# A decoder block on one core: the unread TensorE products of the dispatch taken out, nine others put at the end of the experts

**Profiler page.** One profiled execution on the slowest core, in us unless ns is written; L12 is line 12 of the kernel. 1 busy time (PEld: TensorE's weight loads), 2 busy tenths in 40 slices (PEclk: granted clock), 3 DMA queues, 4 the chain that ended last, 5 costly groups with the idle time before them and its releaser, 6 DMA issues.

```text
span 1408.8 us, 25227 instructions
## 1 busy us (share of the span) xinstructions
PE 1328.3 (94%) x9853; PEld 999.4 (71%) x9853; DVE 1090.9 (77%) x1627; ACT 726.7 (52%) x1377; POOL 721.5 (51%) x1009
## 2 busy tenths in 40 slices
PE   9765699999999999999999999999999988999898
PEld 5444577777777787878686868686868675877665
DVE  1459999888888888888888888979797865255557
ACT  1353465555565646464646464656565543435455
POOL 0524456555565656464646474747474753340434
PEclk7877899999999999999999999999999999999999
DMA  9451212121212121212122222222221340021412
GB/s 370 165 187 35 81 45 74 53 73 54 72 54 72 53 72 53 73 54 76 58 71 68 61 69 64 69 57 73 55 69 47 87 143 17 15 61 47 152 39 84
DMA packets 57021, 109.85 MB, mean 78 GB/s; under 512 B 9422, under 2 KB 37574, under 8 KB 55750
## 3 DMA queue, kind: packets, MB, share of 16 engines
q1 hardware_dynamic: 39814, 61.64, 14.4%
q0 software_dynamic: 14848, 41.96, 10.2%
q10 hardware_dynamic: 2240, 4.63, 0.9%
HBM read 98.24 MB, written 9.95 MB: 77 GB/s over the span
## 4 chain that ended last, share of the span: by engine, by line
PE 84%; DVE 9%; issue 2%; POOL 2%; DMA 1%; ACT 1%; SPq 1%; POOLq 0%; DVEq 0%; ACTq 0%
PE side_bank L379 49%; PE score_bank L379 31%; DVE cand_val L1112 2%; DVE cand_idx L1113 2%; PE score_bank L732 2%; DVE x_sum L1136 1%; POOL v_rows L1330 1%; PE side_bank L732 1%; POOL exp L1359 1%; DMA sc_in<-shared_compress 1%; DVE dispatchedT L1268 1%; PE side_bank L530 0%; PE score_bank L588 0%; DMA shared_compress<-xT_by_step 0%; DVE pos_onehot L1123 0%
## 5 line engine op out<-in xcount | busy, mean ns | idle before, releaser
L877 ACT COPY score_row<-score_bank 128x512 f32<-128x512 f32 x512 | 298.7, 588 | 174.3 <-PE score_bank L379 100.1
L1112 DVE MAX8 cand_val<-score_row 128x8 f32<-128x2048 f32 x128 | 292.2, 2283 | 103.4 <-ACT score_row L877 103.4
L1330 POOL DMA_INDIRECT v_rows<-in_V,top_idx x256 | 248.1, 969 | 188.6 <-DVE top_idx L1126 106.3
L1359 POOL TENSOR_SCALAR exp<-exp,exp_bound 128x256 f32<-128x256 f32 x512 | 243.0, 490 | 125.9 <-ACT exp L889 125.3
L1113 DVE FIND_INDEX8 cand_idx<-cand_val,score_row 128x8 uint32<-128x2048 f32 x128 | 292.5, 2285 | 0.0
L379 PE MATMUL score_bank<-keysT_hi,qT_hi 128*128 128x512 f32 x512 | 218.6, 427 | 30.7 <-ACT score_row L877 29.6
L379 PE MATMUL score_bank<-keysT_lo,qT_hi 128*128 128x512 f32 x512 | 205.3, 401 | 0.0
L379 PE MATMUL score_bank<-keysT_hi,qT_lo 128*128 128x512 f32 x512 | 205.1, 401 | 0.0
L889 ACT ACTIVATE exp<-side_bank 128x512 f32<-128x512 f32 x256 | 139.0, 595 | 86.8 <-PE side_bank L379 86.8
L379 PEld LDWEIGHTS score_bank<-keysT_hi,qT_hi 128*128 128x128 f32 x512 | 98.2, 192 | 69.4 <-ACT score_row L877 34.5
L379 PE MATMUL side_bank<-qT_heads,kT 64*128 64x256 f32 x1024 | 145.2, 402 | 0.0
(11 more groups left out here) (200 smaller groups left out, 2296.5 us busy)
## 6 DMA issues: line engine op xcount, KB each, us to landing
kT<-den_scratch SPq DMA_DIRECT2D x62, 256.0 KB, 3.9
f_quads<-in_f POOLq DMA_DIRECT2D x32, 256.0 KB, 3.6
comp_then_wqkv_raw<-in_comp SPq DMA_DIRECT2D x6, 1024.0 KB, 18.2
xT_by_step<-in_xTs SPq DMA_DIRECT2D x4, 1024.0 KB, 9.3
keysT_raw<-in_KmT ACTq DMA_DIRECT2D x8, 512.0 KB, 13.4
xT_in<-in_xT SPq DMA_DIRECT2D x16, 256.0 KB, 3.8
x_sum<-in_x SPq DMA_DIRECT2D x32, 128.0 KB, 2.1
ctxT_in<-in_ctxT SPq DMA_DIRECT2D x16, 256.0 KB, 4.6
```

What stands on the lines that cost most here:

```text
L877: nc.scalar.copy(srow[n // PER % 2][:, i * CB:(i + 1) * CB], scb[n % 3]).then_inc(sem("score_evac"), 1)
L1112: own(nc.vector.max(cv[:, tile, cs], srow[g % 2][:, :]))
L1330: pool.indirect_dma_start(out=vg[:, k, :], out_offset=None, in_=V_rows, in_offset=bass.IndirectOffsetOnAxis(ap=i8[:, tile, k:k + 1], axis=0))\
L1359: last = nc.gpsimd.tensor_scalar(ex[i % NEX][:, k, :], ex[i % NEX][:, k, :], ub[:, k, c:c + 1], E_LO, ALU.min, ALU.max)
```

**Timings so far.**

| | us |
|---|---|
| median of 3 runs (lowest, highest) | 1410.86 (1408.49, 1416.77) |
| the profiled execution, its own time | 1410.62 |
| span of its trace | 1408.8 |
| PE busy | 1328.3 (94% of the span) |
| DVE busy | 1090.9 (77%) |
| ACT busy | 726.7 (52%) |
| mean granted clock of TensorE | 0.969 |

**Reference program.**

```python
x = _layernorm(x + _L0_attn_ref(...), axis=-1)      # top-8 rows out of 8192 keys
x = _layernorm(x + _L0_xattn_ref(...), axis=-1)     # cross attention, 16 heads
x = _layernorm(x + _L0_ffn_ref(...), axis=-1)

def _L0_ffn_ref(x, controller, f1, bias, f2):
    grouped = x.reshape(B, g, t, d)                                   # t = 32 tokens
    logits = jnp.einsum('bgtd,des->bgtes', grouped, controller) + tie
    perm = (logits == jnp.max(logits, axis=-3, keepdims=True)).astype(x.dtype)
    dispatched = jnp.einsum('bgtd,bgtes->bgesd', grouped, perm)
    inner = jax.nn.relu(jnp.einsum('bgesd,desf->bgesf', dispatched, f1) + bias)
    intermediate = jnp.einsum('bgesf,esfd->bgesd', inner, f2)
    return jnp.einsum('bgesd,bgtes->bgtd', intermediate, perm).reshape(B, L, d)
```

**Change tried.**

`busy` makes products of the identity with itself that nobody reads. Before, each of the 16 odd tiles of the dispatch had one of them, written beside its own results. Now the dispatch has none. Four stand in the last `expert_out`, between its wait for the hidden values and its waits for the copies, and five behind it, ahead of the waits for the last two copies. They write to the PSUM bank of the even quads' hidden values, which has been read by then.

```diff
             def busy(n):
 
-                return mm(set4[n % 2][:, 2, D:D + P], idn[:, :], idn[:, :])
+                for _ in range(n):
+                    mm(pp[0][:, 0:P], idn[:, :], idn[:, :])
...
             def expert_out(j):
                 hidden_done(pe, 2 * j)
                 hidden_done(pe, 2 * j + 1)
+                if 2 * j + 2 == NQ:
+                    busy(4)
                 if j >= 1:
                     unit_done(pe, 2 * j - 2)
...
                     last = dispatch(n)
-                    if n % 2:
-                        last = busy(n)
                 if n + 2 < NT:
                     last = perm_transpose(n + 2)
...
                     expert_in(2 * j + 3)
                 if j >= 0:
                     expert_out(j)
+            busy(5)
             unit_done(pe, NQ - 2)
             unit_done(pe, NQ - 1)
             for n in range(-2, NT):
```

**Predicted.** TensorE was taken to set the end in both places: 3.2 us from the dispatch plus 1.7 us from the clock at the end of the experts make 4.9 us, giving 1405.9 us, between 1402.5 and 1410.8 us.

**Outcome.** The kernel needs nearly the same time, 0.43% less.

| | before | changed |
|---|---|---|
| median, us (16 runs each) | 1410.95 | 1405.87 |
| lowest to highest | 1408.49 to 1416.77 | 1402.85 to 1410.03 |
| ratio, 95% interval | | 0.9957 [0.9945, 0.9970] |
| profiled execution, own time / span | 1410.62 / 1408.8 | 1409.37 / 1407.6 |
| mean granted clock | 0.969 | 0.978 |

By the medians the changed kernel is 5.1 us faster. The ratio in the table, 0.9957, is not that of the two medians (0.9964) and stands for 6.1 us; its interval is 4.2 to 7.8 us. The two spans differ by only 1.2 us, because the traced execution of the changed kernel reached the dispatch 6.4 us later (1264.85 us against 1258.49 us), in a part where both run the same program. The stages behind that point are therefore compared one by one.

What follows compares the result with a forecast made beforehand.

Steps and rivals of the forecast that it cites:

- the size that was thought likeliest: Whole kernel: a change within 0.5%, chance 0.72, against 0.23 for faster by over 0.5% and 0.05 for slower.
- The dispatch: Dispatch, odd tiles: each falls from 1.30 to 1.07 us without its unread product; fourteen times 0.23 us is 3.2 us.
- two products free: Dispatch: tile 9's product hides behind ScalarE's copy, tile 13's behind VectorE's selection for the last batch, so removing them gains nothing.
- the count of fourteen: Dispatch: of the sixteen unread products, fourteen cost 0.23 us each, 3.2 us in all.
- The clock at the end: End of the experts: clock stays at 2.4 GHz; last expert product gains 0.4 us, first 16 transposes 1.3 us, together 1.7 us.
- Both pauses filled: End of the experts: four products in a pause of about 1.4 us, five in one of about 1.5 us, hold the clock.
- cost nothing: End of the experts: nine new products of 0.23 us each lie inside the two pauses and add no time.
- The clock in the dispatch: Dispatch, second half (20 us): clock falls and stays low, adding about 11 us less 3.2 us, about 1419 us; slower: chance 0.05.

**Why the prediction was right in its time, and where its steps missed.**

The forecast was 1405.9 us, and the median is 1405.87 us. The direction held, and so did the size that was thought likeliest, a change within half a per cent. That the two agree to a tenth of a microsecond is luck: the gain is 4.2 to 7.8 us by the interval, and the sum of the prediction lacked a term. The main cause of the gain is shown: TensorE sets the end in both places, and less of its time is spent there. The dispatch fell from 40.93 to 37.63 us, the stretch from the last expert products to the first product of the combination from 7.96 to 5.73 us, and what follows took 58.4 us in every trace. With only the sixteen unread products of the dispatch taken out, the kernel took 0.9970 [0.9958, 0.9982] of the time before; with only the nine products put at the end of the experts, 0.9983 [0.9969, 0.9996]. The two parts add up to the whole, 0.9957 [0.9945, 0.9970], within their intervals.

- **The dispatch: 3.2 us foretold, 3.3 us measured.** The prediction said that an odd tile, 1.30 us with its unread product, falls to the 1.07 us of an even one. It did, and the stage fell from 40.93 to 37.63 us; with the products put back it took 40.93 us again. This could be read before the change, since even and odd tiles differed in that product alone and ScalarE and VectorE already kept pace with the even ones. The prediction called two products free, those of tiles 9 and 13. Tile 9's was: PE's idle time ahead of tile 10 grew from 0.25 to 0.47 us. Tile 13's was not: from tile 13 to tile 14 it took 1.81 us before and 1.60 us after. Tile 1's was free instead, 1.37 us from tile 1 to tile 2 in both kernels. So the count of fourteen that cost time came out by luck, and the last of them, at tile 31, gave back 0.39 us and not 0.22 us, as the experts begin when its copies are done.
- **The clock at the end: 1.7 us foretold, 2.2 us measured, and 0.2 us more ahead of it.** The mechanism was right. The granted clock, 0.50 from about 1343 us to 1349 us before, stays at 1.00; the last expert products fall from 1.62 to 1.22 us and the first 16 transposes from 3.66 to 2.16 us. The term was sized too small: the sum stopped at these 16 transposes and gave them two later groups of 8 as the measure (2.32 us, where 2.16 us was measured). The next 8 were slow as well, 1.29 us before and 0.96 us after, and from the last expert products to the first product of the combination it took 7.96 us before and 5.73 us after. The 2.2 us are not the same in every execution, as the moment of the fall is not: in three other kernels in which the first pause stayed open, the fall came elsewhere and the stretch took 6.86, 6.88 and 7.19 us. The Trainium skill, page "TensorE: Matmul & The Clock Gate", section "Part 1: The HAM clock gate (the "warmup" mystery)", says that the gate has two rates and is set by how busy the engine has recently been. The trace agrees: the clock is 0.50 or 1.00 there, and it fell after a pause of 1.4 us at the end of a stage in which PE was idle again and again.
- **Both pauses filled: more than was needed.** The prediction put four products in the first pause and five in the second, and counted on both. With the four alone the clock stayed at 1.00 through the second pause, with PE idle in it, and the stretch took 5.72 us. With the five alone the clock fell as the last expert products began and the stretch took 6.86 us; with neither it took 6.88 us, behind the same lighter dispatch. In these traces, one of each, the four do all of it. That the nine "cost nothing" was right as long as the clock stays up; where it had fallen, the five held TensorE 0.6 us beyond the end of the copies (1348.24 and 1347.64 us). With the four, the last expert step even begins 2.36 us after the one before it instead of 2.56 us. Why is not shown.
- **The clock in the dispatch, the way in which it could have come out slower: it did not happen.** The fear was that without the unread products the clock falls inside the dispatch and stays low. The granted clock is 1.00 over the whole dispatch of the changed kernel, and its tiles 2 to 7 and 14 to 29, away from the last batch's work, take 1.07 or 1.08 us each. The kernel's mean clock, 0.969 and 0.978 in the two traces, says nothing here: in executions of the kernel before alone it lies between 0.969 and 0.979.
- **A third term that the sum lacked.** The prediction put the experts between the two places at nothing. They, whose instructions are the same up to the last step, took 43.0 and 42.7 us in two traces of the kernel before and 40.9 and 41.2 us in two of the changed one. TensorE stood still in the middle of products, with nothing named that it waited for. The long steps were the third, fifth and seventh in both traces before; the longest was the sixth in one trace after and the eighth in the other. With 48 unread products more in an early pause of the kernel before, the experts took 40.9 us, so the unread products of the dispatch are not a sufficient cause; with 16 more early in the changed kernel they took 40.4 us, so the place in TensorE's program alone is not it either, as far as one trace of each shows. The Trainium skill, page "Runtime: NRT & Kernel Launch", section "Instruction fetch mechanics", says that the code is streamed in blocks of 16 KiB and that crossing from one to the next is mostly hidden. The trace of the kernel before has 8 packets of that size in the 43 us of the experts, on a queue that it names instruction. Only three steps were long, so most of these packets came without one. That the pauses are theirs is argued, not shown.

From the start of the dispatch to the end of the kernel the changed kernel is 7.6 us shorter in the first pair of traces and 7.1 us in the second: 3.3 us in the dispatch, 2.1 and 1.6 us in the experts, 2.2 us at the end. The runs show 6.1 us by the ratio and 5.1 us by the medians, and their interval reaches to 7.8 us. So the forecast's 4.9 us lies nearer to the medians than its terms account for, since they left out the experts and had the end too small. How much of the experts' 1.6 to 2.1 us and of the end's 2.2 us comes through on average is not shown, as the part ahead of the dispatch moves by more than that from one execution to the next. With only the dispatch lightened, the same trace reading gives 6.5 us, and the runs gave 4.2 us (2.5 to 5.9 us).

**What to carry to other kernels.**

An unread product that is to keep the clock up belongs in a pause of TensorE, not in a row of products where TensorE sets the pace: in the dispatch most of them cost 0.22 us each, and the clock stayed at 1.00 there without them. Where a stage ends in several pauses, try to fill the first one, ahead of the wait and behind the operands that are there already; here four products in the first of two pauses did what nine did, and five in the second alone won nothing. And compare stages, not spans, when a change is worth a few tenths of a per cent: here the part ahead of the change moved by 6.4 us between the traces of the two kernels and by 10 us between two traces of one, more than the change is worth.

**What the runs showed of the hardware that was not expected.**

- A pause of 1.4 us, from 1341.0 to 1342.4 us, was followed by a granted clock of 0.50 from about 1343.0 us in the kernel before, and a pause of 1.5 us after a filled one by none. How long the fall takes to come differs: counted from the start of the first open pause it came after about 2.0 us in the kernel before, 3.4 us with only the dispatch lightened (at 1345.6 us), 1.4 us with only the second pause filled, and 4.2 us in the kernel before with 48 products more early on. The last of these has all the products in its dispatch, so a late fall does not need a lighter dispatch.
- TensorE can stand still for 0.2 to 0.7 us in the middle of products with no engine to blame. With the program of before the steps that this stretched were the same in three traces; in the changed kernel they were not the same in two. In single traces with 64 instructions more or 192 more ahead of the stage (16 and 48 products, each recorded as two weight loads and two matmuls), where and how often it happened changed again.
